# A decoder's last stage: time mixing and experts in one loop, or in three parts with gathered tokens

## The chip, the cores and the metric

The kernel runs on one core of a Trainium2 chip. It is written by hand for the five engines: PE (TensorE, matrix products), DVE (VectorE), ACT (ScalarE), POOL (GpSimd) and SP (SyncE, which here only issues transfers). The metric is device time in microseconds: the median of three runs, 2823.86 us (2822.57 to 2829.78). One more run was profiled.

## The reference

Two decoder layers work on 8 sequences of 256 tokens with 512 features. The change touches only the end: the time mixing (a recurrence along the tokens), its layer norm, and a mixture of experts with its layer norm.

```python
# time mixing, per channel, along the 256 tokens; k = x, v = the context
ww = u + kt;  q = max(pp, ww)
y_t = (exp(pp-q)*aa + exp(ww-q)*vt) / (exp(pp-q)*bb + exp(ww-q))
ww2 = pp + w; q2 = max(ww2, kt)
aa, bb, pp = exp(ww2-q2)*aa + exp(kt-q2)*vt, exp(ww2-q2)*bb + exp(kt-q2), q2
x = layernorm(x + y)
# experts: 8 of them, each 512 -> 256 -> 512, every token uses the best two
scores = x @ router_w                      # 8 scores per token
weights, idx = top_k(softmax(scores), 2);  weights /= weights.sum()
act_e = silu(x @ gate_proj[e]) * (x @ up_proj[e])
out = sum over the two chosen e of weights_e * (act_e @ down_proj[e])
x = layernorm(x + out)
```

## The kernel before

The layers run one after the other. The last stage is one function, `time_and_experts_layers`, called from `build_program`; what stands ahead of it (some 2110 us) is not changed. A matrix product of float32 data is made of three bfloat16 products (`split_matmul`, L130: high by high, high by low, low by high), so each operand is kept as a high and a low part: ACT copies the high part (a cast), DVE or POOL subtracts it from the original for the low part.

The stage goes through the sequences one by one, with a fixed order per engine written out by `slots`. For sequence b, the eight experts follow each other. For each expert, PE multiplies all 256 tokens of the sequence with the gate and up matrices (`gate_up`: 48 products with 256 moving columns), ACT takes a tanh (L1933), DVE makes the gated product (L2019, L2023), ACT and POOL split it (L1937, L2108), PE multiplies with the down matrix one expert later (`down`: 12 products with 512 moving columns), and DVE adds the result into x with the token's weight for that expert (L2029), which is zero for six experts out of eight. So all tokens go through all experts.

Between the experts of sequence b, the pieces of the time mixing of sequence b+1 are put in, at the slots that the dictionary at the end of each engine's block names: keys, values, `maximum` (the running maximum as a scan, L1963, and logs, L1967 to L1975), `sums` (scan, L1982), `quotient` (scan and four products, L1987 to L1996), `invert` (reciprocals in two halves, L2002), and `close_time` (residual and layer norm). At the start of a sequence, `begin` turns x with PE, splits it, computes the eight scores and `route` on DVE makes the weights in 17 short steps. The sequences 0, 1, 6 and 7 are written out; 2 to 5 are two passes of a loop (`Fori`) that holds two sequences each. The weights of the experts are loaded and split during the first sequence (`split`; POOL makes the low part of the down matrix, DVE those of gate and up).

Transfers are issued by SP alone: x and the context of the next sequence, the weights, and the finished rows. POOL issues none. DVE and POOL work on the same tiles in SBUF at the same time in the time mixing: POOL subtracts the logs `add` (L2082) and `past` (L2084) and multiplies `add_v` (L2089) and `now_v` (L2092).

Of the kernel before, what the change touches and what calls it, by code (L numbers as in the profile page):

```python
# [7 lines left out]
FP8 = mybir.dt.float8e4  # L8
ALU = mybir.AluOpType
# [3 lines left out]
P = 128  # L13
# [1684 lines left out]
FT = F // P  # L1698


def time_and_experts_layers(k, x_in, x_out):

# [3 lines left out]
    with ExitStack() as local:  # L1714
# [4 lines left out]
        tr_ps, d_ps = bank("tr_ps", 2), bank("d_ps", 2)  # L1719
        g_ps, u_ps = [bank(f"g_ps{i}") for i in range(2)], [bank(f"u_ps{i}") for i in range(2)]  # L1720

        KINDS = ("gate", "up", "down")
        w_gate, w_up = (split_sb(f"w_{y}", [P, EXPERTS, KT, F]) for y in KINDS[:2])
        w_down, w_router, rank = split_sb("w_down", [P, EXPERTS, FT, DM]), split_sb("w_router", [P, KT, EXPERTS]), sb("rank", [P, NT, EXPERTS])
        raw, raw_router = [sb(f"raw_{y}", [P, KT * F]) for y in KINDS], sb("raw_router", [P, KT, EXPERTS])
        part = lambda kind, e, y: (w_gate, w_up, w_down)[kind][y][:, e].rearrange("p t f -> p (t f)")

        w_rows, w, u, neg_w, w_all = sb("w_rows", [KT, 2, P]), sb("w", [P, KT]), sb("u", [P, KT]), sb("neg_w", [P, KT]), sb("w_all", [P, KT, L + 1])
        x4, c = sb("x4", [P, NT, DM]), sb("c", [P, NT, DM])
        key, pp, aa, bb, keep, add, add_v = (sb(y, [P, KT, L + 1]) for y in ("key", "pp", "aa", "bb", "keep", "add", "add_v"))  # L1730
        val, q, past, now, now_v, num, den = (sb(y, [P, KT, L]) for y in ("val", "q", "past", "now", "now_v", "num", "den"))

        x, xt = pairs("x", [P, NT, DM]), split_sb("xt", [P, KT, L])
        score, hot0, hot1, weight = (sb(y, [P, NT, EXPERTS]) for y in ("score", "hot0", "hot1", "weight"))
        top0, top1, pick, odds, w0, w1 = (sb(y, [P, NT]) for y in ("top0", "top1", "pick", "odds", "w0", "w1"))
        th, gated, h = sb("th", [P, 512]), sb("gated", [P, 512]), sb("h", [P, 512])
        hs = [split_sb(f"hs{i}", [P, FT, L]) for i in range(2)]

        bn, mv = sb("bn", [P, NT, 6]), sb("mv", [P, 4, NT])
        var, rstd = pairs("var", [P, NT]), pairs("rstd", [P, NT])  # L1740
        names = ("gate_in", "up_in", "down_in", "router_in", "router_hi", "router_lo", "rank_done", "split_hi", "split_lo", "split_down", "w_in", "w_turned", "w_exp", "w_steps", "x_in", "c_in", "k_turned", "v_turned", "k_done", "v_done",
                 "pp_done", "keep_log", "add_log", "q_done", "past_log", "now_log", "kept", "added", "pasted", "nowed", "add_v_done", "now_v_done",
                 "sum_steps", "num_done", "den_done", "inv_done", "y_done", "y_turned", "x_done", "time_ln_steps", "time_var_ready", "time_rstd_ready", "time_ln_done",
                 "stored0", "stored1", "turned", "xt_hi", "xt_lo", "routed", "route_steps", "odds_done", "odds_exp", "weighted",
                 "gu_done", "th_done", "gated_done", "h_done", "h_hi", "h_lo", "down_done", "summed", "ln_steps", "var_ready", "rstd_ready", "ln_done")
        (gate_in, up_in, down_in, router_in, router_hi, router_lo, rank_done, split_hi, split_lo, split_down, w_in, w_turned, w_exp, w_steps, x_loaded, c_loaded, k_turned, v_turned, k_done, v_done,
         pp_done, keep_log, add_log, q_done, past_log, now_log, kept, added, pasted, nowed, add_v_done, now_v_done,
         sum_steps, num_done, den_done, inv_done, y_done, y_turned, x_done, time_ln_steps, time_var_ready, time_rstd_ready, time_ln_done,
         stored0, stored1, turned, xt_hi, xt_lo, routed, route_steps, odds_done, odds_exp, weighted,
         gu_done, th_done, gated_done, h_done, h_hi, h_lo, down_done, summed, ln_steps, var_ready, rstd_ready, ln_done) = (  # L1750
             local.enter_context(nc.semaphore(f"te_{n}")) for n in names)
        stored, raw_in = [stored0, stored1], [gate_in, up_in, down_in]
        block = local.enter_context(nc.Block())
        rows = lambda t, b: t[bass.ds(b * L, L), :].rearrange("(i p) d -> p i d", p=P)
        by_tile = lambda ps: ps.rearrange("p (t c) -> p t c", c=L)
        before, after = (lambda t: t[:, :, 0:L]), (lambda t: t[:, :, 1:L + 1])
        line = lambda t: t[:].rearrange("p t c -> p (t c)")
        ROUTE_STEPS = 17
        EARLY = 3

        def slots(eng, time, begin, expert, down, end, split=lambda e: None):

            def slot(b, n, par, first=False, last=False):
                it = b * EXPERTS
                begin(b, n, par, (lambda: None) if first else lambda: (down(it - 1, EXPERTS - 1, 1 - par), end(b - 1, 1 - par)))
                for e in range(EXPERTS):
                    expert(it + e, e)  # L1770
                    if e:
                        down(it + e - 1, e - 1, par)
                    if first and e + EARLY < EXPERTS:
                        split(e + EARLY)
                    if e in time and not last:
                        time[e](b + 1, n + par, 1 - par)
            for e in range(EXPERTS):
                if e in time:
                    time[e](0, 0, 0)
                if e % 2 and e // 2 < EARLY:  # L1780
                    split(e // 2)
            slot(0, 0, 0, first=True)
            slot(1, 0, 1)
            with eng.Fori(1, B // 2 - 1) as i:
                slot(2 * i, i, 0)
                slot(2 * i + 1, i, 1)
            slot(B - 2, B // 2 - 1, 0)
            slot(B - 1, B // 2 - 1, 1, last=True)
            down(B * EXPERTS - 1, EXPERTS - 1, 1)
            end(B - 1, 1)  # L1790

        @block.sync
        def _(sp):
            for n, name in enumerate(("decay", "first")):
                sp.dma_start(w_rows[:, n, :], k.a[f"L1_xattn_time_{name}"].rearrange("(t p) -> t p", p=P)).then_inc(w_in, 16)

            def load(b):

                if not (isinstance(b, int) and b == 0):
                    sp.wait_ge(v_turned, b)  # L1800
                sp.dma_start(c[:], rows(ctx_rows, b)).then_inc(c_loaded, 16)
                if not (isinstance(b, int) and b == 0):
                    sp.wait_ge(x_done, b)
                sp.dma_start(x4[:], rows(x_in, b)).then_inc(x_loaded, 16)

            def store(b, par):
                sp.wait_ge(ln_done, NT * (b + 1))
                sp.dma_start(rows(x_out, b), x[par][:]).then_inc(stored[par], 16)
            load(0)
            sp.dma_start(raw_router[:], a["L1_ffn_router_w"].rearrange("(t p) e -> p t e", p=P)).then_inc(router_in, 16)  # L1810
            for e in range(EXPERTS):
                for kind, name in enumerate(KINDS):
                    if e:
                        sp.wait_ge(split_lo if kind < 2 else split_down, 2 * (e - 1) + kind + 1 if kind < 2 else e)
                    sp.dma_start(raw[kind][:].rearrange("p (t n) -> p t n", n=DM if kind == 2 else F),
                                 a[f"L1_ffn_{name}_proj"][e].rearrange("(t p) n -> p t n", p=P)).then_inc(raw_in[kind], 16)
                if e == EARLY:
                    load(1)
            load(2)
            with sp.Fori(0, B // 2 - 2) as i:  # L1820
                for par in range(2):
                    store(2 * i + par, par)
                    load(2 * i + par + 3)
            store(B - 4, 0)
            load(B - 1)
            for b in range(B - 3, B):
                store(b, b % 2)
            for par in range(2):
                sp.wait_ge(stored[par], 16 * (B // 2))

        @block.tensor
        def _(pe):
            pe.wait_ge(w_in, 32)
            for n in range(2):
                last = pe.transpose(tr_ps[:, n * KT:(n + 1) * KT], w_rows[:, n, :], k.ident[0:KT, 0:KT])
            last.then_inc(w_turned, 1)

            def turn(src, done):
                for t in range(KT):
                    for i in range(NT):  # L1840
                        last = pe.transpose(tr_ps[:, t * L + i * P:t * L + (i + 1) * P], src[:, i, t * P:(t + 1) * P], k.ident[:])
                last.then_inc(done, 1)

            def turn_keys(b, n, par):
                pe.wait_ge(x_loaded, 16 * (b + 1))
                if isinstance(b, int) and b == 0:
                    pe.wait_ge(w_steps, 2)
                else:
                    pe.wait_ge(route_steps, ROUTE_STEPS * (b - 1) + 1)
                turn(x4, k_turned)  # L1850
# [27 lines left out]
            def gate_up(it, e):  # L1878
                if isinstance(it, int) and it < EXPERTS:
                    pe.wait_ge(split_lo, 2 * (e + 1))  # L1880
# [280 lines left out]
```

## Time and profile before

| | us |
|---|---|
| median of three runs | 2823.86 |
| the profiled run | 2826.87 |
| its span on the core | 2825.1 |
| last stage, first transfer issued at | 2110.2 |
| the stage ends with the span at | 2825.1 |

| engine, whole span | busy us | share |
|---|---|---|
| PE | 2338.0 | 83% |
| PE weight load | 1715.1 | 61% |
| DVE | 1944.1 | 69% |
| ACT | 1090.2 | 39% |
| POOL | 846.2 | 30% |

A row of a timeline gives the start in us from the start of the span, the length in us, the engine, the line of the kernel, the operation, the tiles it writes and reads, and in brackets how long the engine had been idle and what released it. A matmul is pipelined: its length is longer than the distance to the next one, so the price of one in a stream is the distance between two starts.

### The profile page before, as it was taken

The page shows a single profiled execution, that of the slowest core. Times are in us where ns is not written, and L with a number is a line of the kernel's source. Part 1 is how long each engine was busy: PE and PEld are TensorE (multiplying, and loading weights), DVE is VectorE, ACT ScalarE, POOL GpSimd, SP SyncE. Part 2 cuts the span into 40 slices and gives each one's busy share as a digit, 9 for nine tenths or more (in the row PEclk, how much of TensorE's full clock was granted, in tenths as well). Part 3 has the DMA queues.
Part 4 walks back from the last instruction along what each step waited for, and adds up shares of the span by engine and source line. Part 5 has one row for each costly group of instructions (what it writes and reads, how often), then busy time and mean ns, then how long its engine had stood idle before and what let it go on. Part 6 is the DMA issues. An engine that isn't in the chain of part 4 may idle for free. (4 is left out here: it accounts for less than half of the span.)

```text
span 2825.1 us, 58275 instructions
## 1 busy us (share of the span) xinstructions
PE 2338.0 (83%) x20574; PEld 1715.1 (61%) x20777; DVE 1944.1 (69%) x3800; ACT 1090.2 (39%) x2624; POOL 846.2 (30%) x748
## 2 busy tenths in 40 slices
PE   4699999999999999995735599989852788898888
PEld 4587777777777777772312355555522566666665
DVE  5556666666666565755868577777848987777884
ACT  3344444434443434342434176666622322212211
POOL 0044434344444444443202011111212433313231
PEclk8799999999999999997867799999965999999999
DMA  4500000000000000004313200001012300000000
GB/s 180 171 1 1 23 0 22 0 22 0 22 0 22 0 22 0 16 0 152 119 68 111 75 8 24 24 23 38 16 53 89 105 16 23 23 24 23 16 1 16
DMA packets 59547, 109.54 MB, mean 39 GB/s; under 512 B 4437, under 2 KB 13809, under 8 KB 58641
## 3 DMA queue, kind: packets, MB, share of 16 engines
q1 hardware_dynamic: 59408, 107.75, 11.0%
q8 instruction: 80, 1.31, 0.2%
q14 instruction: 59, 0.48, 0.1%
HBM read 86.77 MB, written 20.97 MB: 38 GB/s over the span
## 5 line engine op out<-in xcount | busy, mean ns | idle before, releaser
L130 PE MATMUL bc_ps<-xt_hi,win_hi 128*128 128x256 bf16 x1024 | 279.6, 273 | 0.0
L130 PE MATMUL bc_ps<-xt_lo,win_hi 128*128 128x256 bf16 x1024 | 279.5, 273 | 0.0
L130 PE MATMUL bc_ps<-xt_hi,win_lo 128*128 128x256 bf16 x1024 | 279.4, 273 | 0.0
L727 POOL TENSOR_TENSOR ys_lo<-y,ys_hi 128x256 bf16<-128x256 f32 x128 | 86.1, 672 | 608.5 <-ACT ys_hi L598 608.5
L722 POOL TENSOR_TENSOR mixs_lo<-mix,mixs_hi 128x768 bf16<-128x768 f32 x128 | 211.2, 1650 | 138.7 <-ACT mixs_hi L594 138.7
L591 ACT ACTIVATE decay<-decay 128x768 f32<-128x768 f32 x128 | 108.3, 846 | 297.3 <-DVE decay L631 297.3
L618 DVE TENSOR_TENSOR xv_lo<-xz_ps,xv_hi 128x256 bf16<-128x256 f32 x128 | 54.2, 423 | 216.2 <-ACT th L589 216.2
L616 DVE TENSOR_TENSOR bc_lo<-bc_ps,bc_hi 128x512 bf16<-128x512 f32 x128 | 88.4, 691 | 138.3 <-ACT bc_hi L586 135.1
L130 PE MATMUL xz_ps<-win_hi,xt_hi 128*128 (+1 forms) x1024 | 178.1, 219 | 0.0
L130 PE MATMUL xz_ps<-win_hi,xt_lo 128*128 (+1 forms) x1024 | 178.1, 219 | 0.0
L130 PE MATMUL xz_ps<-win_lo,xt_hi 128*128 (+1 forms) x1024 | 178.1, 219 | 0.0
L631 DVE SCALAR_TENSOR_TENSOR decay<-e_ps,run_col,far 128x256 f32<-128x256 f32 (+1 forms) x512 | 177.5, 408 | 0.3
L2108 POOL TENSOR_TENSOR te_hs_lo<-te_h,te_hs_hi 128x512 bf16<-128x512 f32 x64 | 87.0, 1359 | 297.6 <-ACT te_hs_hi L1937 297.6
L1570 DVE TENSOR_REDUCE at_neg_top<-at_s_ps 128x2 f32<-128x512 f32 (+1 forms) x192 | 123.3, 683 | 64.3 <-PE at_s_ps L1416 61.1
L588 ACT CAST xv_hi<-xz_ps 128x256 bf16<-128x256 f32 x128 | 47.7, 372 | 260.4 <-PE xz_ps L130 260.4
L130 PE MATMUL te_d_ps<-te_w_down_lo,te_hs_hi 128*128 128x512 bf16 x256 | 104.2, 407 | 50.3 <-POOL te_hs_lo L2108 41.3
L130 PE MATMUL te_g_ps<-te_xt_hi,te_w_gate_hi 128*128 128x256 bf16 x512 | 142.7, 279 | 0.0
L130 PE MATMUL te_g_ps<-te_xt_lo,te_w_gate_hi 128*128 128x256 bf16 x512 | 142.3, 278 | 0.0
L130 PE MATMUL te_g_ps<-te_xt_hi,te_w_gate_lo 128*128 128x256 bf16 x512 | 142.1, 277 | 0.0
L130 PE MATMUL te_u_ps<-te_xt_hi,te_w_up_hi 128*128 128x256 bf16 x512 | 139.6, 273 | 0.0
L130 PE MATMUL te_u_ps<-te_xt_hi,te_w_up_lo 128*128 128x256 bf16 x512 | 139.6, 273 | 0.0
L130 PE MATMUL te_u_ps<-te_xt_lo,te_w_up_hi 128*128 128x256 bf16 x512 | 139.6, 273 | 0.0
(409 smaller groups left out, 7530.0 us busy)
## 6 DMA issues: line engine op xcount, KB each, us to landing
in_rows<-in_L_attn_W_in_dram SPq DMA_DIRECT2D x16, 1024.0 KB, 5.5
out_rows<-in_L_attn_W_out_dram SPq DMA_DIRECT2D x4, 1024.0 KB, 11.7
x_sb<-in_x_dram SPq DMA_DIRECT2D x8, 512.0 KB, 4.4
res<-in_x_dram SPq DMA_DIRECT2D x8, 512.0 KB, 3.8
x_scratch<-res SPq DMA_DIRECT2D x8, 512.0 KB, 2.8
cx_x<-x_scratch SPq DMA_DIRECT2D x8, 512.0 KB, 5.0
cx_c<-in_ctx_dram SPq DMA_DIRECT2D x8, 512.0 KB, 5.8
cx_res<-x_scratch SPq DMA_DIRECT2D x8, 512.0 KB, 3.8
```

Of the source, the lines that this page charges most:

```text
L130: last = pe.matmul(out, lhs[i], rhs[j], start=start and n == 0, stop=stop and n == len(PARTS) - 1, skip_group_check=not check)
L588: act.copy(xv[par][0][:], flat(xz_ps[:, 0:L])).then_inc(xv_hi, 1)
L591: act.activation(decay[:], decay[:], ACT.Exp, scale=-1.0).then_inc(decay_done, 1)
L616: dve.tensor_tensor(bc[1][:], flat(bc_ps[:]), bc[0][:], ALU.subtract).then_inc(bc_lo, 1)
L618: dve.tensor_tensor(xv[par][1][:], flat(xz_ps[:, 0:L]), xv[par][0][:], ALU.subtract).then_inc(xv_lo, 1)
L631: last = dve.scalar_tensor_tensor(decay[:, h, lo:hi], e_ps[:, h * L + i * P:(h + 1) * L], r_s, k.far[:, 0:hi - lo], ALU.subtract, ALU.max)
L722: pool.tensor_tensor(mixs[1][:], mix[:], mixs[0][:], ALU.subtract).then_inc(mix_lo, 1)
L727: pool.tensor_tensor(ys[1][:], y[:], ys[0][:], ALU.subtract).then_inc(y_lo, 1)
L1570: dve.tensor_reduce(neg_top[p % 4][:, 4 * i + 2 * h:4 * i + 2 * h + len(parts)], ps[:].rearrange("p (g c) -> p g c", c=w), AX.X, ALU.max, ...
L2108: pool.tensor_tensor(hs[e % 2][1][:], by_tile(h[:]), hs[e % 2][0][:], ALU.subtract).then_inc(h_lo, 1)
```

## The change

The function is replaced by three: `place_experts` reserves what has to live through both parts, `time_layer` does the time mixing of all eight sequences with routing, and `experts_layer` does the experts and the end.

- In `time_layer` DVE, ACT, POOL and PE go through the sequences with nothing of the experts between them. The logs are rearranged: `keep` and `now` are one subtraction of 1024 elements each on DVE in place of four and eight pieces of 256; `past` and `now` after that come from ACT (eight Relu pieces of 256 elements and two exponentials); POOL no longer computes `past`. The low parts of all three weight matrices of expert b are now made by POOL, during sequence b. The routing keeps the two best experts as one-hot rows; PE counts, with a triangular matrix, how many earlier tokens chose each expert; DVE turns that into a row number for each token and choice, and POOL writes the token numbers with four indirect transfers per sequence into a table in memory.
- `experts_layer` first computes from the counts which expert each of 39 blocks belongs to (39 is what 4096 choices in blocks of 128 can need at most, and all 39 always run). For each block POOL gathers the 128 token rows with one indirect transfer, PE turns them, multiplies with gate and up together (12 products with 512 moving columns), turns the gated result, and multiplies with the down matrix (6 products with 512 columns). The expert's number is loaded into a PE register, and the weights are addressed with it. The block's rows go to memory.
- At the end POOL gathers for each token its two result rows (four indirect transfers per sequence), ACT and DVE weigh them, POOL adds the first to x, and the layer norm and the store follow.

```diff
+TILES = B * NT
+ROOM = B * L
+BLOCKS = 2 * B * L // P + EXPERTS - 1
...
+            maximum(0)
+            for b in range(B):
+                sums(b)
+                if b + 1 < B:
+                    maximum(b + 1)
+                if b:
+                    split_x(b - 1)
+                quotient(b)
+                if b:
+                    route(b - 1)
+                close_time(b)
+                if b:
+                    send(b - 1)
+            split_x(B - 1)
+            route(B - 1)
+            send(B - 1)
...
+            def send(b):
+                pool.wait_ge(goal_done, 2 * (b + 1))
+                pool.wait_ge(cleared, 16)
+                for s in range(2):
+                    for i in range(NT):
+                        pool.indirect_dma_start(table, bass.IndirectOffsetOnAxis(ap=goal_i[b % 2][:, s, i:i + 1], axis=0),
+                                                token[:, NT * b + i:NT * b + i + 1], None).then_inc(sent[b % 2], 16)
             def split(e):
-                pool.wait_ge(split_hi, 3 * e + 3)
-                pool.tensor_tensor(part(2, e, 1), raw[2][:], part(2, e, 0), ALU.subtract).then_inc(split_down, 1)
+                for kind in range(3):
+                    pool.wait_ge(split_hi, 3 * e + kind + 1)
+                    pool.tensor_tensor(part(kind, e, 1), raw_part(kind), part(kind, e, 0), ALU.subtract).then_inc(split_lo, 1)
+            logs(0)
+            products(0)
+            for b in range(B):
+                if b + 1 < B:
+                    logs(b + 1)
+                    products(b + 1)
+                root(b)
+                if b:
+                    send(b - 1)
+                split(b)
+            send(B - 1)
...
+            for j in range(BLOCKS + 1):
+                if j < BLOCKS:
+                    e = pe.value_load(of_block_i[0:1, j:j + 1], min_val=0, max_val=EXPERTS - 1)
+                    pe.wait_ge(xt_hi, j + 1)
+                    pe.wait_ge(xt_lo, j + 1)
+                    if j > 1:
+                        pe.wait_ge(h_done, j - 1)
+                    gate_up(j, e, range(2))
+                if j:
+                    turn_h(j - 1)
+                if j + 1 < BLOCKS:
+                    turn_x(j + 1)
+                if j < BLOCKS:
+                    gate_up(j, e, range(2, KT)).then_inc(gu_done, 1)
+                if j:
+                    down(j - 1, e_last)
...
+            for j in range(BLOCKS):
+                if j > 1:
+                    pool.wait_ge(turned, j - 1)
+                gather(xg[j % 2][:], x_in, rows_i[:, j:j + 1], gathered[j % 2])
+            pool.wait_ge(goal_known, 1)
+            for i in range(2):
+                pool.wait_ge(y_stored[i], 16 * ((BLOCKS - i + 1) // 2))
...
+            for b in range(2):
+                fetch(b)
+            for b in range(B):
+                pool.wait_ge(weighed, NT * (b + 1))
+                pool.wait_ge(x_loaded[b % 3], 16 * (b // 3 + 1))
+                pool.tensor_tensor(x[b % 3][:], x[b % 3][:], y0[b % 3][:], ALU.add).then_inc(first_added, 1)
+                if b:
+                    root(b - 1)
+                if b + 2 < B:
+                    fetch(b + 2)
+            root(B - 1)
...
-        time_and_experts_layers(k, x4, rows_of(out))
+        with ExitStack() as late:
+            place_experts(k, late)
+            time_layer(k, x4, x5, table)
+            experts_layer(k, x5, ys, table, rows_of(out))
```

## Rows read from the trace of the kernel before

**Rows 1.** Busy time by stretch: PE, weight load, DVE, ACT, POOL, PEclk, DMA share, GB/s.
```profile
2110.00:2170.00 60.00, 6.22 (x26) 4.99 (x26) 51.41 (x53) 15.53 (x17) 19.11 (x9) 0.50 0.39 126
2345.00:2812.00 467.00, 410.15 (x3139) 305.41 (x3179) 352.26 (x559) 92.81 (x138) 128.61 (x79) 0.97 0.05 17
```
**Rows 2.** The chain of waits from 2345 to 2812 us, shares by line.
```profile
by line: issue 29.6%; PE te_d_ps L130 12.2%; PE te_g_ps L130 5.4%; DVE te_x L2029 5.4%; PE te_u_ps L130 5.1%; DVE te_den L2002 4.8%; POOL te_hs_lo L2108 4.4%; DVE te_keep L1967 4.1%; DVE te_gated L2019 3.4%; DVE te_aa L1987 2.9%; DVE te_h L
```
**Rows 3.** Timeline of PE in one expert of a looped sequence: start, length, operation.
```profile
2407.52 0.27 PE L130 MATMUL te_u_ps<-te_xt_lo,te_w_up_hi 128*128 128x256 bf16 x1
2407.63 0.27 PE L130 MATMUL te_u_ps<-te_xt_hi,te_w_up_lo 128*128 128x256 bf16 x1
...
2409.04 0.38 PE L130 MATMUL te_d_ps<-te_w_down_hi,te_hs_hi 128*128 128x512 bf16 x1
2409.25 0.38 PE L130 MATMUL te_d_ps<-te_w_down_lo,te_hs_hi 128*128 128x512 bf16 x1
...
2410.33 1.04 PE L1862 MATMUL te_tr_ps<-ident,te_num 128*128 128x128 f32 x8
```
**Rows 4.** Timeline of PE in the first layer, weights addressed by a register.
```profile
407.28 0.38 PE L130 MATMUL acc_ps<-wout_hi,ys_lo 128*128 128x512 bf16 x1
407.50 0.38 PE L130 MATMUL acc_ps<-wout_hi,ys_hi 128*128 128x512 bf16 x1
```
**Rows 5.** Timeline of DVE and POOL, time mixing of sequence 0.
```profile
2119.38 2.30 DVE L1963 TENSOR_TENSOR_SCAN te_pp<-te_w_all,te_key 128x1028 f32<-128x1028 f32 x1 [2.37 <-ACT te_key L1912]
...
2143.57 1.22 DVE L1991 TENSOR_TENSOR te_den<-te_bb,te_past 128x1024 f32<-128x1024 f32 x1
...
2152.44 6.56 DVE L2002 RECIPROCAL te_den<-te_den 128x512 f32<-128x512 f32 x2
...
2165.70 1.42 DVE L50 BATCH_NORM_STATS2 te_bn<-te_x 128x6 f32<-128x512 f32 x2
...
2168.34 0.17 DVE L58 TENSOR_SCALAR te_mv<-te_mv 128x2 f32<-128x2 f32 x1
2168.54 0.17 DVE L102 TENSOR_SCALAR te_var<-te_mv 128x2 f32<-128x2 f32 x1
2168.79 0.69 POOL L2104 TENSOR_TENSOR te_rstd<-te_var,neg_half 128x2 f32<-128x2 f32 x1 [6.47 <-DVE te_var L102]
2169.52 1.00 DVE L108 TENSOR_SCALAR te_x<-te_x,te_mv,te_rstd 128x512 f32<-128x512 f32 x2 [0.81 <-POOL te_rstd L2104]
```
**Rows 6.** Timeline of DVE, then of POOL, at 2126 us: both read SBUF.
```profile
2125.81 1.26 DVE L1971 SCALAR_TENSOR_TENSOR te_q<-te_key,te_u,te_pp 128x256 f32<-128x256 f32 x3
2127.11 7.47 DVE L1975 SCALAR_TENSOR_TENSOR te_now<-te_key,te_u,te_q 128x256 f32<-128x256 f32 x4
...
2127.15 2.18 POOL L2084 TENSOR_TENSOR te_past<-te_pp,te_q 128x1024 f32<-128x1024 f32 x1 [2.74 <-DVE te_q L1971]
...
2131.56 2.35 POOL L2089 TENSOR_TENSOR te_add_v<-te_add,te_val 128x1024 f32<-128x1024 f32 x1
```
**Rows 7.** Groups of the last stage: count, busy us, mean ns, idle before.
```profile
L2019 DVE SCALAR_TENSOR_TENSOR te_gated<-te_th,te_g_ps 128x512 f32<-128x512 f32 x64 | 43.4, 678 | 47.7 <-ACT te_th L1933 46.4
L1937 ACT CAST te_hs_hi<-te_h 128x512 bf16<-128x512 f32 x64 | 39.6, 618 | 210.4 <-DVE te_h L2023 210.4
```
**Rows 8.** Timeline of PE where it had waited for POOL.
```profile
2421.53 0.39 PE L130 MATMUL te_d_ps<-te_w_down_hi,te_hs_hi 128*128 128x512 bf16 x1 [2.33 <-POOL te_hs_lo L2108]
...
2424.28 0.63 PE L130 MATMUL te_d_ps<-te_w_down_hi,te_hs_hi 128*128 128x512 bf16 x1
2424.71 0.63 PE L130 MATMUL te_d_ps<-te_w_down_lo,te_hs_hi 128*128 128x512 bf16 x1
```
**Rows 9.** Transfers by line: count, size of one, median us from issue to landing.
```profile
te_x<-x_scratch SPq DMA_DIRECT2D x8, 512.0 KB, 3.6
out_dram<-te_x SPq DMA_DIRECT2D x8, 512.0 KB, 2.8
```
**Rows 10.** Timeline of SP: the issue of one transfer.
```profile
2111.27 0.47 SPq L1804 DMA_DIRECT2D te_x<-x_scratch  x1
```

More of the change, by code:

```diff
@@ L1730, in time_and_experts_layers, with part, raw_part @@
+        def part(kind, e, y):
+            return k.w_down[y][:, e] if kind == 2 else k.w_gu[y][:, e, :, kind * F:(kind + 1) * F]
+        def raw_part(kind):
+            return raw[kind][:].rearrange("p (t n) -> p t n", n=DM if kind == 2 else F)
+        w_rows, w, u, neg_u, neg_w, w_all = sb("w_rows", [KT, 2, P]), sb("w", [P, KT]), sb("u", [P, KT]), sb("neg_u", [P, KT]), sb("neg_w", [P, KT]), sb("w_all", [P, KT, L + 1])
+        x4, c = pairs("x4", [P, NT, DM]), sb("c", [P, NT, DM])
         key, pp, aa, bb, keep, add, add_v = (sb(y, [P, KT, L + 1]) for y in ("key", "pp", "aa", "bb", "keep", "add", "add_v"))
-        val, q, past, now, now_v, num, den = (sb(y, [P, KT, L]) for y in ("val", "q", "past", "now", "now_v", "num", "den"))
+        val, past, now, now_v, num, den = (sb(y, [P, KT, L]) for y in ("val", "past", "now", "now_v", "num", "den"))
@@ L1756, in time_and_experts_layers @@
+        by_tile = lambda ps: ps[:].rearrange("p (t c) -> p t c", c=L)
         before, after = (lambda t: t[:, :, 0:L]), (lambda t: t[:, :, 1:L + 1])
         line = lambda t: t[:].rearrange("p t c -> p (t c)")
[L1758 to L1790, printed above, removed]
@@ L1792, in _, with load, load_weights, store @@
+        tiles = lambda t, b: t[:, NT * b:NT * (b + 1)]
+        CONST_STEPS, ROUTE_STEPS, GOAL_STEPS = 7, 15, 5
         @block.sync
         def _(sp):
+            def load(b):
+                if b:
+                    sp.wait_ge(v_turned, b)
+                sp.dma_start(c[:], rows(ctx_rows, b)).then_inc(c_loaded, 16)
+                if b > 1:
+                    sp.wait_ge(x_done, b - 1)
+                sp.dma_start(x4[b % 2][:], rows(x_in, b)).then_inc(x_loaded[b % 2], 16)
+            def load_weights(e):
+                for kind, name in enumerate(KINDS):
+                    if e:
+                        sp.wait_ge(split_lo, 3 * (e - 1) + kind + 1)
+                    sp.dma_start(raw_part(kind), a[f"L1_ffn_{name}_proj"][e].rearrange("(t p) n -> p t n", p=P)).then_inc(raw_in[kind], 16)
+            def store(b):
+                sp.wait_ge(ln_done, NT * (b + 1))
+                sp.dma_start(rows(x_out, b), x[b % 2][:]).then_inc(stored[b % 2], 16)
@@ L1819, in _ @@
[L1819 to L1827, printed above, removed]
+            load_weights(0)
+            sp.wait_ge(const_step, CONST_STEPS)
+            sp.dma_start(table.rearrange("(r c) o -> r (c o)", r=P), no_token[:]).then_inc(cleared, 16)
@@ L1828, in _ @@
+            load(1)
+            for b in range(B):
+                if b + 2 < B:
+                    load(b + 2)
+                if b + 1 < EXPERTS:
+                    load_weights(b + 1)
+                store(b)
             for par in range(2):
@@ L1901, in _, with count @@
-            slots(pe, {0: turn_keys, 1: turn_values, 6: turn_back}, begin, gate_up, down, none)
+            def count(b):
+                pe.wait_ge(hot_done, b + 1)
+                pe.wait_ge(const_step, CONST_STEPS)
+                for col, lhs, i, start in ((0, tri, 0, True), (1, tri, 1, False), (1, ones_b, 0, False), (2, ones_b, 0, False), (2, ones_b, 1, False)):
+                    last = pe.matmul(r_ps[:, (2 + col) * EXPERTS:(3 + col) * EXPERTS], lhs[:], hot_b[:, i, :], start=start, stop=(i == 1),
+                                     skip_group_check=True)
+                last.then_inc(counted, 1)
@@ L1919, in exps @@
-            def exps(b, n, par):
-                for t, log, done in ((after(keep), keep_log, kept), (after(add), add_log, added), (now[:], now_log, nowed), (past[:], past_log, pasted)):
-                    act.wait_ge(log, b + 1)
-                    act.activation(t, t, ACT.Exp).then_inc(done, 1)
-            def begin(b, n, par, last_one):
+                if b:
+                    act.wait_ge(now_log, b)
+                    act.wait_ge(add_log, b)
+                act.copy(after(key), by_tile(kv_ps)).then_inc(k_done, 1)
@@ new lines, in values, with exps @@
+            def values(b):
+                act.wait_ge(v_turned, b + 1)
+                if b:
+                    act.wait_ge(now_v_done, b)
+                act.copy(val[:], by_tile(kv_ps)).then_inc(v_done, 1)
+            def exps(b):
+                act.wait_ge(w_steps, 4)
+                act.wait_ge(keep_log, b + 1)
+                for t in range(KT):
+                    last = act.activation(keep[:, t, 1:L + 1], keep[:, t, 1:L + 1], ACT.Exp, scale=-1.0, bias=w[:, t:t + 1])
+                last.then_inc(kept, 1)
+                act.wait_ge(add_log, b + 1)
+                act.activation(after(add), after(add), ACT.Exp).then_inc(added, 1)
+                act.wait_ge(now_log, b + 1)
+                for t in range(KT):
+                    last = act.activation(past[:, t, :], now[:, t, :], ACT.Relu, bias=u[:, t:t + 1])
+                last.then_inc(past_steps, 1)
+                for t in range(KT):
+                    last = act.activation(now[:, t, :], now[:, t, :], ACT.Relu, scale=-1.0, bias=neg_u[:, t:t + 1])
+                last.then_inc(now_steps, 1)
+                act.wait_ge(past_steps, b + 1)
+                act.activation(past[:], past[:], ACT.Exp, scale=-1.0).then_inc(pasted, 1)
+                act.wait_ge(now_steps, b + 1)
+                act.activation(now[:], now[:], ACT.Exp, scale=-1.0).then_inc(nowed, 1)
@@ L2025, in down, with split_x @@
[L2025 to L2030 removed]
+                close_layer(dve, b, x[b % 2], bn, mv, var, rstd, ln_steps, var_ready, rstd_ready, ln_done)
+            def split_x(b):
+                dve.wait_ge(xt_hi, b + 1)
+                dve.tensor_tensor(xt[1][:], by_tile(xt_ps), xt[0][:], ALU.subtract).then_inc(xt_lo, 1)
@@ L2067, in _ @@
-            dve.wait_ge(router_hi, 1)
-            dve.tensor_tensor(w_router[1][:], raw_router[:], w_router[0][:], ALU.subtract).then_inc(router_lo, 1)
-            def split(e):
-                for kind in range(2):
-                    dve.wait_ge(split_hi, 3 * e + kind + 1)
-                    dve.tensor_tensor(part(kind, e, 1), raw[kind][:], part(kind, e, 0), ALU.subtract).then_inc(split_lo, 1)
-            slots(dve, {1: maximum, 2: sums, 3: quotient, 4: invert(0), 5: invert(1), 6: close_time}, begin, inner, down, end, split)
+                w0, w1 = (tiles(k.share[s], b) for s in range(2))
@@ new lines, in split @@
+            def split(e):
+                for kind in range(3):
[3 more added lines that the diff above has]
+            products(0)
+            for b in range(B):
+                if b + 1 < B:
+                    logs(b + 1)
+                    products(b + 1)
+                root(b)
+                if b:
+                    send(b - 1)
+                split(b)
```

602 lines of the change are left out of this document (409 added, 193 removed).

## The prediction

> **What bounds the kernel now.** I read the busy time by stretch first, then the chain of waits, then the timelines of PE, DVE and POOL. Only the last stage counts, 2109.8 to 2825.1 us: 715 us. In its first 60 us DVE is busy for 51.4 and PE for 6.2; from 2345 to 2812 us PE is busy for 410 of 467 us (88%) at a granted clock of 0.97, DVE for 352 [rows 1]. In that second stretch the chain names PE's three products in small shares, "issue" with 29.6%, and DVE's and POOL's pieces between them [rows 2]: PE is the bound, with bubbles where an expert waits for the split of its gated product. An expert costs PE 48 products 0.11 us apart and 12 products 0.215 us apart [rows 3]: 5.2 + 2.6 = 7.8 us, 64 times, 501 us. The time mixing costs next to nothing there, because DVE does it beside PE.
>
> **The change part by part.** The 64 passes over 256 tokens become 39 passes over 128. But the three parts now stand one behind another, so what was hidden is paid.
>
> *Part one, time mixing: DVE sets the end.* One sequence on DVE, from the lone sequence 0 [rows 5]: three scans at 2.30 = 6.9; nine products, differences and splits of 1024 elements at 1.22 (keep, now, den and num twice each, num by den, the residual, the low part of x) = 11.0; reciprocals 6.6; bn_stats 1.4; 32 short steps 0.20 apart (8 moments, 17 routing, 7 sending) = 6.4; normalizing 1.0; the wait for POOL's root 0.8 (end of L102 to start of L108) and for ACT's exponential 0.2. Sum 34.3 us. ACT needs about half of that, PE less: their pieces for sequence b+1 start a whole sequence ahead.
>
> To that comes POOL. Four pieces of `now` took 7.47 us where 0.42 each, 1.7 in all, is the free price (three of `q` in 1.26); meanwhile POOL ran three operations from 2127.15 to 2133.91 [rows 6]. DVE lost 5.8 us to 6.8 us of POOL, 0.85 of it. In the new order POOL has `add`, `add_v`, `now_v` and three splits of weights per sequence, about 2.3 us each. `add_v` falls beside the reciprocal, which has one input; the other five, 11.4 us, meet subtractions and scans with two SBUF inputs: the splits are queued behind `send`, which waits for the end of DVE's sequence, so they start with the next sequence's scans. Loss 0.85 x 11.4 = 9.7 us. So 44.0 us per sequence, bounded by 34.3 below (nothing lost) and 55.1 above (all of POOL's 11.4 us, and four scatters at 2.35 us on top, all lost).
>
> The Trainium skill, page "SBUF — State Buffer", section "Who interferes with whom", says that a DVE instruction with two SBUF inputs and a POOL instruction that reads SBUF exclude each other, and that the second fully blocks until the first ends. By that rule all 11.4 us are lost instead of 9.7, 1.7 us per sequence, 14 us in all and 2786 us at the end; the row shows 0.85, and I keep the row.
>
> Start: the first scan stays at 2119.4 [rows 5]; then scan 2.3, `add` on POOL 2.3, four pieces and one exponential on ACT 2.8: first sums at 2126.8. Eight sequences 352; no ninth `maximum` -7; no routing beside the first sequence -7. Tail: turning 2, high and low part 2.2, router 0.8, 17 and 7 steps 5, four scatters at 1.2, landing 2.8, block's end 2: 20. Part one ends at 2126.8 + 352 - 14 + 20 = 2485.
>
> *Between the parts* stand some 22 short steps (4.5), the fetch of the table (1.2 + 2.8), two copies and a transposition (1), the first gather (1.2 + 2.8), its turning and split (2.3, cast 0.62 [rows 7]) and the block's start (about 1): 17 us, to 2502.
>
> *Part two: PE.* A block is 18 products with 512 columns at 0.215 = 3.9 us and six float32 transpositions at 0.13 (1.04 for 8 [rows 3]) = 0.8: 4.65 us. Weights addressed by a register cost nothing: in the first layer the same form also follows at 0.22 [rows 4]. ACT has two pieces of 512 and two of 256, about 2.0 us, DVE the same (0.62 and 0.68 for 512 [rows 7]): both are below PE, and the gated product has the down products of the block before and half of the next gate products, 2.6 us, to get ready in 1.6. The gather of block j waits until block j-2 is turned, two blocks (9.3 us) ahead of its use; issue and landing need about 4. The register load stands ahead of a block's products while the six down products still run (1.3 us): at nothing; uncovered and as long as a transfer's issue, 0.47 [rows 10], it would be 18 us. 39 blocks make 181 us; the old loop lost 12% of its time on PE, with longer dependencies. I take 7%: 195 us (181 to 213), to 2697.
>
> *Part three: POOL.* Store of the last block 3.9 (0.62 + 0.47 [rows 10] + 2.8 [rows 9]); then 32 gathers, 8 additions at 2.35, 8 roots at 0.69; then 10 for the last sum, moments, root, normalization and store. The trace before has no indirect transfer. Bounds for its time on POOL: 0.47, the issue of a plain one on SP [rows 10], and 2.35, a POOL operation over 1024 elements [rows 6]; 128 addresses are more than the two elements of the root, 0.69 [rows 5], and I take 1.2, nearest to that row. 3.9 + 38.4 + 18.8 + 5.5 + 10 = 76.6 us (53 to 113). Transfers hide: 2 MB per sequence in 8 us, and a plain 512 KB takes 2.8 to 3.6 us [rows 9].
>
> The Trainium skill, page "DMA: Bandwidth & Descriptors", section "Latency and other measured facts", gives about 1 us as the first-byte time of a transfer whose descriptors POOL writes. As an estimate by that page with 1.0 in place of 1.2, the third part would take 70 us and the end would be 6 us earlier; no row here shows such a transfer.
>
> Sum: 2485 + 17 + 195 + 76.6 = 2773.6 for the span that was 2825.1. The run around a span takes 1.8 us more (2826.87), and the profiled run lies 3.0 above the median of 2823.86, so I set 2773 against the median: 51 us or 1.8% less.
>
> **The rivals.**
> *A, POOL stands in DVE's way throughout.* The three splits and the four scatters of every sequence fall on scans and subtractions, and DVE waits for all of them: 55.1 us per sequence, 8 x 11.1 = 89 more, 2862 us, slower. It decides from 50.5 us per sequence on, where the gain of 51 is gone. For it: the 0.85 of [rows 6]. Against: DVE gets through between two POOL operations, and the sending may be short.
> *B, half clock in the blocks.* After a wait of 2.33 us PE's products stand 0.43 us apart, the 1.2 GHz level, instead of 0.215 [rows 8]. If each block has such a wait, a block costs 18 x 0.43 + 6 x 0.26 = 9.3 us, 39 of them 363: 2941 us. Against: in the old loop with waits of this kind the granted clock was still 0.97 [rows 1].
> *C, gathers at the upper bound.* With 2.35 us each, part three grows by 32 x 1.15 = 37 and the tail of part one by 5: 2815 us, on the border to no change.
> *D, little is lost to POOL.* If the splits fall beside the reciprocal, only `add` and `now_v` cost (3.9): 38.2 us per sequence, 46 less, 2727 us.
> That the change does less than it says is no case: 39 blocks run whatever the routing, and 39 x 128 rows against 64 x 256 is fixed.
>
> **How the numbers follow.** Forecast 0.52 (its own range 2740 to 2805), A 0.14, B 0.07, C 0.12, D 0.15. A measurement of this kernel tells 0.3% (8.5 us) from no change, so faster is below 2815. Faster: 0.52 + 0.15 + half of C 0.06 = 0.73. Same: 0.03 of C and 0.02 at the edges of A = 0.05. Slower: 0.12 of A, B 0.07, 0.03 of C = 0.22. The range leaves out B, the upper half of A and the lower end of D, in all 0.19: 2705 to 2840.
>
> **What would show it.** In the profile after: distance between two scans `pp`, 44 us (38 for D, over 50 for A), DVE without idle time, and POOL's splits at the start of a sequence beside stretched scans; the first block's products at about 2505, 39 blocks 5.0 us apart at 0.215 us per product; indirect issues of 1.2 us back to back on POOL in the last 75 us. The prediction is wrong in its mechanism if PE's blocks wait for gathers, if DVE idles in part one, or if part three waits for landings rather than for POOL's own time.

## The result, and the profile after

The changed kernel takes 2756.23 us (median of 4 runs, 2754.79 to 2757.78), the kernel before 2826.82 (4 runs beside them): a ratio of 0.9751, 95% interval 0.9734 to 0.9769, 2.5% less. Forecast was 2773 against a median of 2823.86, 1.8% less. The profiled run of after has a span of 2753.1 us.

Read first the busy time by stretch, cut where the three parts meet (columns as in [rows 1]):

```profile
2126.00:2470.00 344.00, 64.62 (x468) 54.07 (x466) 305.65 (x389) 105.25 (x166) 182.97 (x87) 0.51 0.28 63
2470.00:2486.00 16.00, 1.49 (x6) 0.98 (x6) 4.80 (x20) 0.59 (x1) 5.44 (x10) 0.50 0.39 133
2486.00:2665.00 179.00, 177.51 (x928) 95.11 (x929) 77.21 (x161) 73.98 (x154) 34.02 (x36) 0.99 0.33 110
2665.00:2753.10 88.10, 1.23 (x6) 0.38 (x4) 33.87 (x104) 23.28 (x33) 57.74 (x48) 0.53 0.55 177
```

Each part has its own busy engine, the one that the forecast named: DVE (306 of 344 us), PE (178 of 179, at a granted clock of 0.99, the 2.4 GHz level), POOL (58 of 88, and its gaps between gathers on top). The old stage took 715 us, the new one 643. The 64 passes that the prediction put at 501 us of products became blocks of 180 us; the time mixing, which had been beside them, came out into the open, and a part that gathers was added.

The timeline of DVE in a middle sequence, start and length in us, is where part one is decided:

```profile
2294.60 3.14 DVE L1989 TENSOR_TENSOR te_num<-te_num,te_now_v 128x1024 f32<-128x1024 f32 x1
2297.66 4.21 DVE L1966 TENSOR_TENSOR_SCAN te_pp<-te_w_all,te_key 128x1028 f32<-128x1028 f32 x1
2301.91 2.96 DVE L1969 TENSOR_TENSOR te_keep<-te_pp 128x1024 f32<-128x1024 f32 x1
2304.79 3.37 DVE L1972 TENSOR_TENSOR te_now<-te_key,te_pp 128x1024 f32<-128x1024 f32 x1
2308.08 1.21 DVE L2008 TENSOR_TENSOR te_xt_lo<-te_xt_ps,te_xt_hi 128x1024 bf16<-128x1024 f32 x1
2309.22 6.54 DVE L1993 RECIPROCAL te_den<-te_den 128x1024 f32<-128x1024 f32 x1
...
2339.19 4.21 DVE L1966 TENSOR_TENSOR_SCAN te_pp<-te_w_all,te_key 128x1028 f32<-128x1028 f32 x1
```

and the timeline of POOL beside it:

```profile
2294.28 2.38 POOL L2114 TENSOR_TENSOR ex_w_gu_lo<-te_raw_gate,ex_w_gu_hi 128x1024 bf16<-128x1024 f32 x1
2296.62 3.10 POOL L2114 TENSOR_TENSOR ex_w_gu_lo<-te_raw_up,ex_w_gu_hi 128x1024 bf16<-128x1024 f32 x1
2299.68 4.11 POOL L2114 TENSOR_TENSOR ex_w_down_lo<-te_raw_down,ex_w_down_hi 128x1024 bf16<-128x1024 f32 x1
2303.75 3.33 POOL L2085 TENSOR_TENSOR te_add<-te_key,te_pp 128x1024 f32<-128x1024 f32 x1
2308.30 2.18 POOL L2092 TENSOR_TENSOR te_add_v<-te_add,te_val 128x1024 f32<-128x1024 f32 x1 [1.22 <-issue]
2313.46 2.34 POOL L2096 TENSOR_TENSOR te_now_v<-te_now,te_val 128x1024 f32<-128x1024 f32 x1 [2.99 <-ACT te_now L1915]
```

Four DVE operations are longer than their price in [rows 5] (2.30 for a scan, 1.22 for the others): by 1.92, 1.91, 1.74 and 2.15, together 7.7 us per sequence. They lie beside four POOL operations, themselves stretched from the 2.1 to 2.2 us that they take alone. add_v and now_v lie beside a subtraction from PSUM and the reciprocal: DVE's operations are not stretched there. Two scans pp are 41.5 us apart.

In the blocks (the timeline of PE, then that of POOL) the products of one block run into those of the next at 0.215 us, and a gather is issued every 4.54 us:

```profile
2563.34 0.38 PE L131 MATMUL mo_y_ps<-ex_w_down_hi,mo_ht_lo 128*128 x1
2563.56 0.38 PE L131 MATMUL mo_gu_ps<-ex_w_gu_hi,mo_xt_hi 128*128 x1
```

```profile
2561.41 0.94 POOL L2402 DMA_INDIRECT mo_xg<-x_scratch,mo_rows_i  x1 [3.60 <-PE mo_xt_ps L2201]
2565.95 0.94 POOL L2402 DMA_INDIRECT mo_xg<-x_scratch,mo_rows_i  x1 [3.60 <-PE mo_xt_ps L2201]
```

POOL waits for PE there (3.6 us before each gather), and once the first gather has landed PE never waits for one. In part three the timeline of POOL shows gathers 1.25 us apart (0.95 and a gap of 0.30), the first of four 1.77, and the addition:

```profile
2697.88 0.72 POOL L2425 TENSOR_TENSOR mo_rstd<-mo_var,neg_half 128x2 f32<-128x2 f32 x1
2698.79 1.48 POOL L2402 DMA_INDIRECT mo_y<-expert_rows,mo_goal_i  x1 [0.19 <-issue]
2700.57 0.95 POOL L2402 DMA_INDIRECT mo_y<-expert_rows,mo_goal_i  x1 [0.30 <-issue]
...
2704.58 2.34 POOL L2431 TENSOR_TENSOR mo_x<-mo_x,mo_y 128x1024 f32<-128x1024 f32 x1 [0.56 <-DMA mo_x<-x_scratch]
...
2722.48 2.34 POOL L2431 TENSOR_TENSOR mo_x<-mo_x,mo_y 128x1024 f32<-128x1024 f32 x1 [0.97 <-DMA mo_x<-x_scratch]
...
2739.26 2.34 POOL L2431 TENSOR_TENSOR mo_x<-mo_x,mo_y 128x1024 f32<-128x1024 f32 x1 [5.27 <-DMA mo_x<-x_scratch]
```

Three of the eight additions wait for the load of x, which waits in the ring of three (three buffers used in turn) for the store of three sequences ago: 6.8 us, which the forecast had at nothing. The chain of waits from 2690 to 2740 us goes by them, with pieces in order of time (start, length):

```profile
2695.57 4.41 DMA out_dram<-mo_x
2699.99 4.45 DMA mo_x<-x_scratch
...
2730.99 4.51 DMA out_dram<-mo_x
2735.51 3.62 DMA mo_x<-x_scratch
```

Three such pairs are 26.25 of its 50 us. By the chain alone one would call part three bound by landings; experiment 3 is there to test that.

### The profile page after: what moved, and what is told of

Its sections match the earlier page's. It is cut to its first block and busy times, and to the rows that moved or that the text cites. A ratio compares the mean times of both kernels' runs of the same rounds, so it can differ in the third digit from the quotient of the medians.

```text
span 2753.1 us, 53155 instructions
## 1 busy us (share of the span) xinstructions
PE 2036.2 (74%) x17914; PEld 1453.3 (53%) x17914; DVE 1826.1 (66%) x3670; ACT 1145.2 (42%) x2772; POOL 923.6 (34%) x816
## 5 line engine op out<-in xcount | busy, mean ns | idle before, releaser
L131 PE MATMUL xz_ps<-xt_lo,win_hi 128*128 128x256 bf16 x512 | 139.6, 273 | 0.0
L131 PE MATMUL xz_ps<-xt_hi,win_lo 128*128 128x256 bf16 x512 | 139.6, 273 | 0.0
L131 PE MATMUL xz_ps<-xt_hi,win_hi 128*128 128x256 bf16 x512 | 139.6, 273 | 0.0
L640 DVE TENSOR_TENSOR mix<-g_ps,decay 128x768 f32<-128x768 f32 x128 | 122.4, 957 | 20.1 <-ACT decay L592 18.9
L1681 POOL TENSOR_TENSOR at_rms<-at_ms,neg_half 128x16 f32<-128x16 f32 x16 | 48.9, 3058 | 235.1 <-DVE at_ms L1607 235.0
L595 ACT CAST mixs_hi<-mix 128x768 bf16<-128x768 f32 x128 | 106.5, 832 | 48.9 <-DVE mix L640 46.9
L1413 PE MATMUL at_s_ps<-at_keys,at_q 32*128 32x512 f32 (+1 forms) x512 | 118.8, 563 | 2.1 <-ACT at_prob_first L1507 1.3
L1507 ACT ACTIVATE at_prob_last<-at_s_ps,at_neg_top 128x256 f32<-128x256 f32 x256 | 118.5, 485 | 0.8
```

Source lines behind the costliest of these rows:

```text
L131: last = pe.matmul(out, lhs[i], rhs[j], start=start and n == 0, stop=stop and n == len(PARTS) - 1, skip_group_check=not check)
L595: act.copy(mixs[0][:], mix[:]).then_inc(mix_hi, 1)
L640: dve.tensor_tensor(mix[:], g_v[:, :, 0:EW], decay[:], ALU.mult).then_inc(mix_done, 1)
L1413: pe.matmul(ps[:, g * width:(g + 1) * width], q[par][rs, m, i * P:(i + 1) * P], keys[par][rs, m, :, 0:(i + 1) * P], start=(g == 0), stop=F ...
L1507: last = act.activation(prob[i][p % 4][:, h, r, :], ps[:, c0:c0 + w], ACT.Exp, bias=neg_top[p % 4][:, col], accum_out=total[r][par][:, p, ...
```

## The experiments

Two questions were open. What makes DVE's operations longer: *X*, DVE and POOL take turns whenever a POOL operation meets a DVE operation with two inputs in SBUF; or *Y*, POOL's work slows DVE whatever DVE's operation reads? And what sets part three: *P*, POOL's own time; or *L*, the landings of stores and loads? Times of the first four stand beside a median of 2824.05 us for the kernel before, of the others beside 2823.47.

**1. No low parts.**

```diff
-                split(b)            # POOL: three low parts per sequence
...
-  [z[:, bass.ds(e, 1), t, :] for z in k.w_gu]
+  [z[:, bass.ds(e, 1), t, :] for z in (k.w_gu[0], k.w_gu[0])]
```

> The three POOL operations per sequence that make the low part of an expert's weights are left out; the blocks take the high part a second time in its place (same number of products). Theory X (a POOL operation and a DVE operation with two SBUF inputs take turns, so DVE loses about the 2.1 us that a POOL operation needs alone): num + now_v, the scan pp and keep fall back from 3.14, 4.21 and 2.96 us to 1.23, 2.30 and 1.22, 5.6 us for each of 7 sequences, 39; the normalization of sequence 0 (4.62 to 1.0) 3.6; the comparison in the last routing (6.97 to 0.17) 6.8. Sum 49: 2707 us; `now` stays at 3.37 beside POOL's `add`. Theory Y (the loss is from bytes shared with whatever else runs, scatters and `add` above all): the splits take little with them, under 15 us: 2741 or more.

Measured 2713.54 us, ratio 0.9599 (0.9573 to 0.9625), some 43 us under the changed kernel. num + now_v, pp and keep are back at 1.22, 2.29 and 1.22, and now stays at 3.37; pp to pp, the distance between two scans, is 35.9 us. The size was put 6 too high, as not seven sequences had been stretched: five had lost the whole 5.6 us, the last only the 1.9 of num + now_v, and the second 1.9 in another scan (28 + 1.9 + 1.9 + 3.6 + 6.8 = 42). Y in the form of this expectation, with scatters (POOL's indirect writes to the table) and `add` as the main cost, is out. That any work of POOL slows DVE is not decided by leaving work out; experiments 2 and 8, which move it, decide that.

The 3.6 and the 6.8 are one row each, at the start and in the tail of part one of the changed kernel. Its timelines of DVE and of POOL:

```profile
2160.82 4.62 DVE L109 TENSOR_SCALAR te_x<-te_x,te_mv,te_rstd 128x512 f32<-128x512 f32 x2 [0.81 <-POOL te_rstd L2100]
...
2446.54 6.97 DVE L2021 TENSOR_TENSOR ex_hot<-te_score,te_top 128x16 f32<-128x16 f32 x1
```

```profile
2160.76 2.13 POOL L2114 TENSOR_TENSOR ex_w_gu_lo<-te_raw_gate,ex_w_gu_hi 128x1024 bf16<-128x1024 f32 x1
2162.84 2.31 POOL L2114 TENSOR_TENSOR ex_w_gu_lo<-te_raw_up,ex_w_gu_hi 128x1024 bf16<-128x1024 f32 x1
...
2446.21 0.96 POOL L2108 DMA_INDIRECT token_table<-te_token,te_goal_i  x1 [0.30 <-issue]
2447.19 2.14 POOL L2114 TENSOR_TENSOR ex_w_gu_lo<-te_raw_gate,ex_w_gu_hi 128x1024 bf16<-128x1024 f32 x1
...
2451.34 2.12 POOL L2114 TENSOR_TENSOR ex_w_down_lo<-te_raw_down,ex_w_down_hi 128x1024 bf16<-128x1024 f32 x1
```

A comparison of 16 columns that takes 0.17 us elsewhere starts while a scatter of POOL runs and ends with the third split, 6.97 us later. The normalization, 1.00 us elsewhere, took 4.62 beside two splits. It reads one tensor of 512 columns and two single columns, so X as worded, two inputs in SBUF, does not say that it would be held; without the splits it takes 1.00 again.

**2. Splits moved.**

```diff
-                    products(b + 1)               # add_v and now_v
+                    products(b + 1)               # add_v alone
+                if b:
+                    split(b - 1, range(2))        # beside the reciprocal
+                if b + 1 < B:
+                    now_product(b + 1)
+                if b:
+                    pool.wait_ge(y_turned, b + 1)
+                    split(b - 1, (2,))            # meant for the residual
-                split(b)
```

SP stores the finished rows before it asks for the next weights.

> The low parts are made one sequence later: two of them on POOL between add_v and now_v, beside the reciprocal, the third when the turned quotient is ready, beside the residual addition (one input in PSUM) and bn_stats (one input); the last expert's behind the last scatter. Theory X (taking turns, only with two SBUF inputs): nearly all of the 49 us come back, less about 1.2 per sequence where now_v now runs past the reciprocal's end into num by den: 2707 to 2720 us, distance between two scans pp 36 to 37.5 instead of 41.5; reciprocal stays at 6.54, bn_stats at 0.7 each. Theory Y (any POOL work slows DVE): the loss moves with the splits, the reciprocal and the residual lengthen by together 4 to 6 us: 2750 to 2760.

Measured 2734.28 us, ratio 0.9679 (0.9651 to 0.9707): half of what X promised. The timeline of DVE, then of POOL, says why:

```profile
2263.22 2.17 DVE L1996 TENSOR_TENSOR te_num<-te_num,te_den 128x1024 f32<-128x1024 f32 x1
...
2267.58 2.07 DVE L2024 TENSOR_TENSOR ex_hot<-te_rank,te_pick 128x16 f32<-128x16 f32 x1
2270.80 1.22 DVE L2002 TENSOR_TENSOR te_x<-te_back_ps,te_x 128x1024 f32<-128x1024 f32 x1
```

```profile
2261.96 2.35 POOL L2098 TENSOR_TENSOR te_now_v<-te_now,te_val 128x1024 f32<-128x1024 f32 x1
2267.50 2.12 POOL L2116 TENSOR_TENSOR ex_w_down_lo<-te_raw_down,ex_w_down_hi 128x1024 bf16<-128x1024 f32 x1 [3.19 <-PE te_back_ps L1838]
```

The third split started as soon as PE had turned the quotient, but DVE still had 17 routing steps ahead of the residual. One of them, of 0.17 us, took 2.07. With num by den at 2.17 instead of 1.22 that is 2.85 us more than without splits, and 35.9 + 2.85 is the 38.8 us that this kernel shows from pp to pp. The two splits beside the reciprocal cost nothing (6.54, as before). So two splits moved without cost and the third failed by its place: what contradicts X would be a longer reciprocal or residual, and neither is longer (6.54 and 1.22).

**3. A ring of eight for x.**

```diff
-  ring(3, "x", [P, NT, DM])
+  ring(B, "x", [P, NT, DM])     # all loads issued during the blocks
```

> Part three has a buffer of x for each sequence, all loaded while the blocks run; no load waits for a store. Theory P (POOL's own time sets part three): only the three waits of POOL's addition for a landing go, 0.6 + 1.0 + 5.3 = 6.8 us: 2749 to 2751; the distance between two additions goes from 8.5 to 9.4 us to 8.5. Theory L (store and load landings, 4.4 us each, set its period through the ring of three): 8.9 us go from each pass of three sequences, some 18 to 22 us: 2734 to 2738.

Measured 2749.9 us, ratio 0.9729 (0.9703 to 0.9755), which overlaps the interval of the changed kernel. From the first gather of part three to the end the trace has 81.1 us (2672.3 to 2753.4) instead of 83.5. POOL waits for no landing any more, and its additions come 8.5 us apart: L, which wanted 18 to 22 us, is out. But of the 6.8 only 2.4 arrived. The last addition now comes right behind the one before, and the timeline of all engines shows what then stood in the way:

```profile
2734.68 4.17 DVE L2366 SCALAR_TENSOR_TENSOR mo_x<-mo_y,ex_share,mo_x 128x512 f32<-128x512 f32 x2 [3.95 <-POOL mo_x L2429]
2735.30 2.33 POOL L2429 TENSOR_TENSOR mo_x<-mo_x,mo_y 128x1024 f32<-128x1024 f32 x1
...
2741.93 1.44 DVE L2366 SCALAR_TENSOR_TENSOR mo_x<-mo_y,ex_share,mo_x 128x512 f32<-128x512 f32 x2
```

DVE's sum for the seventh sequence took 4.17 us instead of 1.42, beside that very addition, and the eighth had to wait until 2741.9 for DVE. So 2.75 of the 4.4 us that are missing went to the same contention as in part one; the rest is time that the eighth would have waited anyway, as DVE does the seventh's statistics and moments first.

**4. DVE adds both rows.** On the ring of eight:

```diff
-   pool.tensor_tensor(x[b][:], x[b][:], y0[b % 3][:], ALU.add)   # and ACT's weighting of y0
+   dve.scalar_tensor_tensor(x[b][:, i, :], y0[b % 3][:, i, :], k.share[0][...], x[b][:, i, :], ALU.mult, ALU.add)
```

> As the ring of eight, and in part three the first gathered row is weighted and added by DVE in one step per tile (two of 0.71 us per sequence), so that POOL's addition (2.35) and ACT's weighting go. Theory P (POOL's own time): POOL keeps 4 gathers 1.25 apart, about 0.5 around them and the root 0.9, 6.4 us per sequence instead of 8.5 to 9; part three goes from 88 to 65 to 70 us: 2733 to 2738, some 15 us under the ring of eight alone. Theory L (landings): it equals the ring of eight within 5 us.

Measured 2734.43 us, ratio 0.9674 (0.9646 to 0.9701). From the first gather to the end 61.7 us instead of 83.5. In the timeline of POOL one sequence's root is 6.06 us behind the last:

```profile
2692.75 0.73 POOL L2422 TENSOR_TENSOR mo_rstd<-mo_var,neg_half 128x2 f32<-128x2 f32 x1
...
2698.81 0.72 POOL L2422 TENSOR_TENSOR mo_rstd<-mo_var,neg_half 128x2 f32<-128x2 f32 x1
```

P holds: with an addition less on POOL the period falls by the addition, from 8.5. DVE, which took the work over, now stands right behind: the last two roots, with no gather between them, are 5.98 us apart (2720.68 and 2726.66), and POOL waits 5.28 us for DVE there.

**5. The difference key - pp on DVE.** One edit in the changed kernel:

```diff
+   dve.tensor_tensor(after(add), after(key), after(pp), ALU.subtract).then_inc(add_log, 1)
-   pool.tensor_tensor(after(add), after(key), after(pp), ALU.subtract).then_inc(add_log, 1)
```

> One edit in the changed kernel: the difference key - pp goes from POOL to DVE, which is the engine that sets part one's end. Theory X (taking turns): DVE does in 1.22 us what costs it 2.15 us beside POOL (now 3.37 instead of 1.22); 0.9 less in each of 7 sequences: 2747 to 2751 us. Rival Z (the stretched operations are shared bandwidth, DVE is simply full): 1.22 us more per sequence, 8 to 10 us longer: 2764 to 2767.

Measured 2750.71 us, ratio 0.9742 (0.9715 to 0.9768). Z is out. By the ratio alone the kernel can't be told from the changed one; in the trace the new operation takes 1.21 us, now falls from 3.37 to 1.21, and first to last scan pp is 257.3 us instead of 263.0. The timeline of DVE:

```profile
2221.90 1.21 DVE L1970 TENSOR_TENSOR te_add<-te_key,te_pp 128x1024 f32<-128x1024 f32 x1
2223.03 1.21 DVE L1973 TENSOR_TENSOR te_now<-te_key,te_pp 128x1024 f32<-128x1024 f32 x1
```

The busiest engine got an operation more and part one became shorter.

**6. Fixed experts.**

```diff
-   e = pe.value_load(of_block_i[0:1, j:j + 1], min_val=0, max_val=EXPERTS - 1)
+   e = j * EXPERTS // BLOCKS
```

> The blocks take the expert by a constant instead of the register loaded per block (so tokens of some blocks meet another expert's weights; all instructions else are the same). As predicted, that the load is covered and a register-addressed product costs nothing: no change, 2753 to 2758 us, blocks 4.54 us apart as before. Rival: the load or the addressing costs its 0.47 us per block: 18 us less, 2738.

Measured 2754.48 us, ratio 0.9759 (0.9729 to 0.979): no change. First to last copy of a block's result is 170.4 us instead of 170.6. The register costs nothing, as forecast.

**7. Half the rows.**

```diff
-   gather(y0[b % 3][:, i, :], ys, goal_i[:, 0, ...], ...)
+   gather(y0[b % 3][0:P // 2, i, :], ys, goal_i[0:P // 2, 0, ...], ...)   # y1 likewise
...
+   for t in y0 + y1: step(dve.memset(t[P // 2:P], 0.0))                  # once, during the blocks
```

> As ring of eight and DVE's addition, but each gather of part three fetches the first 64 of its 128 rows (the others count as zero). Theory F (an indirect issue has a fixed price on POOL): a gather still takes 0.95 us and 1.25 from start to start; time as with all rows, 2730 to 2738. Theory R (the price goes by the rows, as the prediction argued from its 128 addresses): about 0.5 us each; POOL's 6.1 us per sequence fall to about 4.4, and DVE's own 6 us per sequence then set the period, so the time falls by 5 us at most.

Measured 2740.95 us in a single run. The timeline of POOL at the start of part three, where nothing else runs:

```profile
2681.14 0.90 POOL L2401 DMA_INDIRECT mo_y<-expert_rows,mo_goal_i  x1 [0.30 <-issue]
```

0.90 us with 64 rows, 0.95 with 128, so the price hardly goes by the rows: F. The time itself tells nothing: part three was 1.2 us shorter than in experiment 4 but began 7 us later, as the six clearings of the other 64 rows kept DVE busy for 5.5 us during the blocks and PE stood idle for 6.14 us beside them.

**8. All together.** Experiments 3, 4 and 5, and the splits as in 2 but with the third placed by the end of the routing:

```diff
-                    pool.wait_ge(y_turned, b + 1)
+                    pool.wait_ge(route_steps, ROUTE_STEPS * b)
```

> Ring of eight and DVE's addition in part three; in part one the splits moved as before, but the third waits for the end of the routing (so it falls beside the residual addition from PSUM and bn_stats), and key - pp goes from POOL to DVE. Theory X (taking turns only with two SBUF inputs): of the 7.7 us per sequence that DVE now loses, 0.95 stay (num by den beside the late end of now_v) and 1.22 come on top for key - pp: 36.0 us between two scans pp instead of 41.5, with the first normalization (3.6) and the last routing (6.8) 43 us in part one; 21 in part three: 2690 to 2698 us. Theory Y (the loss follows POOL's work wherever it stands): part one gives back 20 at most, as the first move did: 2713 or more.

Measured 2691.82 us, ratio 0.9536 (0.9511 to 0.9562), 64 us under the changed kernel and the fastest of all. The timeline of DVE, then of POOL:

```profile
2244.06 1.22 DVE L1973 TENSOR_TENSOR te_now<-te_key,te_pp 128x1024 f32<-128x1024 f32 x1
...
2252.98 2.64 DVE L1997 TENSOR_TENSOR te_num<-te_num,te_den 128x1024 f32<-128x1024 f32 x1
2259.13 1.23 DVE L2003 TENSOR_TENSOR te_x<-te_back_ps,te_x 128x1024 f32<-128x1024 f32 x1
2260.39 1.42 DVE L51 BATCH_NORM_STATS2 te_bn<-te_x 128x6 f32<-128x512 f32 x2
```

```profile
2252.20 2.34 POOL L2093 TENSOR_TENSOR te_now_v<-te_now,te_val 128x1024 f32<-128x1024 f32 x1
2259.17 2.13 POOL L2111 TENSOR_TENSOR ex_w_down_lo<-te_raw_down,ex_w_down_hi 128x1024 bf16<-128x1024 f32 x1 [4.64 <-DVE ex_share L2034]
```

The third split now lies beside the residual and the statistics, and both keep their times. What is left of the loss is num by den, 1.4 us.

## Why the prediction was right, and where not

The forecast case happened: each part has the bound that it named, and none of the rivals decided. That the sum came so near is partly luck, as errors cancel in it: all that stands ahead of part three was put 31 us too long, part three 10.5 too short. Against the forecast of 2773.6 the span of 2753.1 is 20.5 us shorter:

| step | forecast | measured | difference |
|---|---|---|---|
| first sums start | 2126.8 | 2124.6 | -2.2 |
| part one from there | 358.2 | 346.0 (to 2470.6) | -12.2 |
| between the parts | 17 | 15.3 (to 2485.9) | -1.7 |
| the blocks | 195 | 180.1 (to 2666.0) | -14.9 |
| part three | 76.6 | 87.1 | +10.5 |

- *Part one, mis-sized in one count.* The price came near: 0.85 of 2.28 us, 1.94, for each POOL operation in DVE's way [rows 6]; measured 7.7 over four, 1.93. The count was wrong: I had `now_v` as the fifth, beside DVE's two-input work. It waits for ACT's exponential of now, and so falls beside the reciprocal. So 41.5 us per sequence instead of 44.0, 20 us over eight, and the early distances between scans were shorter still (37.9 us between the third and the fourth). Some 10 us came back in two places that I hadn't seen, the comparison of 6.97 us in the tail and the normalization of sequence 0 (4.62 us instead of 1.00), both beside splits. Rival A needed 50.5 us per sequence; D had 38.2, with no split in the way, but three were.
- The Trainium skill, page "SBUF — State Buffer", section "Who interferes with whom", says that a DVE instruction with two SBUF inputs and a POOL instruction that reads SBUF contend, while one with at most one SBUF input, outside the two-port modes, doesn't. The trace agrees: 1.7 to 2.2 us lost per meeting, the residual from PSUM at 1.22 to 1.23, the reciprocal at 6.54 throughout. One row is open: the normalization, with one tensor in SBUF, lost 3.6 us beside two splits, and whether it ran in such a mode no run here shows. That a waiting instruction can stand back for several of POOL's is in the 6.97 us.
- *The blocks, a step that failed.* The 7% of bubbles that I took from the old loop's 12% don't exist: PE is busy for 177.5 of 179 us, as each block's split has a stretch of the neighbouring blocks' products to hide under (an argument from the order of the code; the trace shows only that the waits are gone). 39 x 4.65 = 181 was the answer. Half clock (rival B) shows in the first six products alone, 0.43 us apart as in [rows 8], then never.
- *Part three, the step that failed most plainly: "Transfers hide".* Three loads of x landed late, 6.8 us; in the chain of waits a store takes 4.41 us and the load behind it 4.45 (above), where [rows 9] has 2.8 and 3.6; gathers are on the way at the same time, but that they are the reason was not tried (the last load, issued after the last gather, took 3.62). Of the rest, the 32 gathers took 43.1 (26 x 1.25 + 6 x 1.77) instead of 38.4, and the tail 11.5 instead of 10. The bound is still POOL (experiments 3 and 4), as forecast; the price of 1.2 us from start to start came near, but for a wrong reason: I argued from 128 addresses, and 64 cost nearly the same (experiment 7). Rival C's 2.35 is out.
- *Register load, gather two blocks ahead:* as forecast (experiment 6; POOL waits 3.6 us for PE in every block).

## What to carry to other kernels

When two engines take turns, the price of an operation is set by where it stands more than by its length: put POOL's work beside DVE's reciprocals, statistics and operations with a PSUM input (not beside the normalization, which lost time here), and count a DVE operation that replaces a colliding POOL one at its gain, not at its length. When a stage is cut into parts, each part gets its own bound and its own small ring of buffers: ask of each ring which store must land before the next load, and ask of each saving what will run closer together. Time a moved piece by what its neighbour engine is doing at that moment (experiment 2), not by the first semaphore that makes it legal.

## What the runs showed that I had not expected

An indirect gather costs POOL 0.95 us with 128 rows and 0.90 with 64, and a gap of 0.30 either way. A scatter issued beside DVE's scans took 2.79 and 1.93 us instead of 0.96, while the scans stayed at 2.30: there it is POOL's time that grows. And an operation of 16 columns can be held for 6.97 us by three of POOL's in a row, 40 times its own time.
